# One block in lots of five tiles for a gated graph stage's end, three normalizations and a router; an eight-bank ring in the gated loop

**Profile.** How to read it: one execution, slowest core, us unless ns; L and a number is a source line. 1 busy time by engine, 2 the same in 40 slices (tenths; PEclk the granted TensorE clock), 3 DMA queues, 4 the chain that set the end, 5 groups by cost and what they waited for, 6 DMA issues and landing times. The chain is left out here.

```text
span 4962.2 us, 81157 instructions
## 1 busy us (share of the span) xinstructions
PE 3850.2 (78%) x18182; PEld 2763.5 (56%) x18183; DVE 2384.7 (48%) x6363; ACT 1103.4 (22%) x3038; POOL 1969.1 (40%) x2112
## 2 busy tenths in 40 slices
PE   3999956739988278299999995757999999943593
PEld 2666634527666256165665653434777777742362
DVE  6777781365554223300000004135888888895122
ACT  2777731100000222000000001112222222322120
POOL 2777746777776557300000000231443444411314
PEclk7999968855556689599999996558999999975796
DMA  6878700043332221455444452323444444412213
GB/s 207 242 218 218 214 20 20 3 140 105 105 105 75 95 79 61 110 141 143 139 136 141 136 144 78 101 69 123 126 129 126 127 130 124 129 43 107 85 63 94
DMA packets 365873, 577.12 MB, mean 116 GB/s; under 512 B 123210, under 2 KB 238069, under 8 KB 365237
## 3 DMA queue, kind: packets, MB, share of 16 engines
q0 software_dynamic: 112752, 288.59, 20.0%
q1 hardware_dynamic: 252004, 285.98, 19.9%
q10 hardware_dynamic: 992, 1.08, 0.1%
HBM read 469.82 MB, written 105.61 MB: 116 GB/s over the span
## 5 line engine op out<-in xcount | busy, mean ns | idle before, releaser
L767 POOL DMA_INDIRECT eg_rows<-t_edge,src_i x416 | 394.2, 948 | 651.0 <-DVE eg_pre L1436 469.3
L1016 PE MATMUL ps<-sum_hot,sum_rows 128*128 128x128 f32 x1664 | 466.4, 435 | 149.2 <-DVE sum_hot L986 108.5
L1202 PE MATMUL ps<-cv_cells,xn 128*128 128x384 f32 (+2 forms) x1600 | 535.4, 492 | 1.3 <-DMA cv_cells<-t_cells 1.3
L1874 PE MATMUL ps<-f_w,featT 128*128 (+1 forms) x1680 | 516.4, 439 | 19.0 <-issue 9.4
L255 POOL DMA_INDIRECT t_cells<-times_seen,cell x416 | 413.4, 994 | 224.1 <-issue 123.9
L1016 PEld LDWEIGHTS ps<-sum_hot,sum_rows 128*128 128x128 f32 x1664 | 359.6, 303 | 256.0 <-issue 234.8
L1913 DVE TENSOR_TENSOR featT<-ps,f_b 128x256 f32<-128x256 f32 (+2 forms) x391 | 170.1, 435 | 626.3 <-PE ps L1874 587.6
L767 POOL DMA_INDIRECT ag_rows<-t_att,src_i x416 | 407.6, 980 | 147.8 <-issue 119.8
L1301 DVE SCALAR_TENSOR_TENSOR cv_h<-ps,dinv,cv_b 128x256 f32<-128x256 f32 x75 | 36.3, 484 | 856.1 <-PE ps L1243 856.1
L767 POOL DMA_INDIRECT sum_rows<-t_row,src_i x416 | 394.7, 949 | 129.7 <-issue 122.9
L1562 POOL IOTA f_iota<- 128x32 f32 x4 | 0.6, 156 | 1121.2 <-ACTq L1559 964.4
(11 more groups left out here) (361 smaller groups left out, 6282.3 us busy)
## 6 DMA issues: line engine op xcount, KB each, us to landing
cv_cells<-t_cells SPq DMA_DIRECT2D x225, 384.0 KB, 3.2
cv_cells<-t_cells SPq DMA_DIRECT2D x75, 448.0 KB, 3.4
t_cells<-zeros SPq DMA_DIRECT2D x17, 1664.0 KB
ag_trow<-t_dst SPq DMA_DIRECT2D x104, 256.0 KB
stage<-t_disp SPq DMA_DIRECT2D x168, 128.0 KB, 2.0
t_back<-featT POOLq DMA_DIRECT2D x168, 128.0 KB
t_cells<-zeros POOLq DMA_DIRECT2D x8, 1664.0 KB
eg_eaT<-in_edge_attr SPq DMA_DIRECT2D x208, 64.0 KB, 2.2
```

The costliest lines, as they stand in the source:

```text
L767: nc.gpsimd.indirect_dma_start(out=rows[:, j, :], out_offset=None, in_=table, in_offset=bass.IndirectOffsetOnAxis(ap=src_i[:, n:n + 1], ax ...
L1016: mm = nc.tensor.matmul(ps[:, j % BANKS, k * EC:(k + 1) * EC], lhs, hot[:, j, :], start=True, stop=True)
L1202: mm = nc.tensor.matmul(ps[:, bank(q, k, half), 0:at.stop - at.start], source(l)[:, s, k * 128:(k + 1) * 128], cells[:, n % CR, at], start ...
L1874: mm = nc.tensor.matmul(ps[0:P, MB(l), 0:out_w], inT[l][0:w, j % R, k, :], weights(e, k), start=(k == 0), stop=(k == kk - 1))
```

**Starting point.**

| | us |
|---|---|
| median of 3 runs | 4961.23 (4959.35 to 4962.22) |
| profiled execution, its own time | 4965.05 |
| its span | 4962.2 |
| TensorE busy in the span | 3850.2 (78%) |
| VectorE busy | 2384.7 (48%) |
| ScalarE busy | 1103.4 (22%) |
| GpSimd busy | 1969.1 (40%) |

**Reference program.**

```python
# x is the residual; _layernorm has no gamma and beta
def _L3_gnn_ref(x, edge_index, edge_attr, W1, b1, W2, b2, Wg, bg, gamma, beta):
    src, dst = (edge_index[0], edge_index[1])
    ei = jnp.concatenate([x[src], edge_attr], axis=-1)
    core = jnp.maximum(ei @ W1 + b1, 0.0) @ W2 + b2
    gate = jax.nn.sigmoid(ei @ Wg + bg)
    msg = gate * core
    agg = jax.ops.segment_sum(msg, dst, num_segments=x.shape[0])
    out = agg + x
    mu = jnp.mean(out, axis=-1, keepdims=True)
    var = jnp.var(out, axis=-1, keepdims=True)
    return (out - mu) * jax.lax.rsqrt(var + EPS) * gamma + beta

def _L3_ffn_ref(x, gamma, beta, Wr, br, W1, b1, W2, b2):
    xn = normalized(x) * gamma + beta                   # 8 experts, 2 of them for each node
    logits = jnp.einsum('bsd,de->bse', xn, Wr) + br
    top_vals, top_idx = jax.lax.top_k(logits, K)
    w = jax.nn.softmax(top_vals, axis=-1)
    ...                                                 # y = sum of w * (gelu(xn W1 + b1) W2 + b2)

x = x + _L3_gnn_ref(_layernorm(x, axis=-1), edge_index, edge_attr_64, ...)
x = x + _L3_ffn_ref(_layernorm(x, axis=-1)[None], ...)[0]
```

**Modification.** In the gated loop, chunk j of eight keeps one PSUM bank for all four of its products, the attribute products of four chunks are issued together, the other parts run fewer chunks ahead, and the one-hot matrices are made by ScalarE (Relu(1 - 2 (iota - target)^2)) instead of VectorE (is_equal). The sums are no longer cleared: they begin with the turned normalized rows that `featT` already holds, so nothing is added afterwards. `sums_to_xn`, n8, n9, n10 and `route` are replaced by one block, `finish_gated`, that goes through five lots of five tiles; n9 and n10 become one normalization, since the second of two has the same mean and a known deviation. Gamma and beta of the expert layer are applied to turned rows, per partition, as ScalarE evicts them: in `finish_gated` for the router and in `expert_tiles` for the experts' rows, which are now sent out without them.

```diff
+    def lot_of(i):
+        return range(RING * i, RING * (i + 1))
+
+    def moments(chain, i, src):
+
+        lot = slice(RING * i, RING * (i + 1))
+        var, diff, m2, mean = (small[:, k, lot] for k in range(4))
+        for t in lot_of(i):
+            chain.mark(nc.vector.bn_stats(stats[:, t, :], src(t)))
+        chain.wait()
+        chain.mark(nc.vector.tensor_tensor(diff, stats[:, lot, 1], stats[:, lot, 4], ALU.subtract))
+        chain.mark(nc.vector.tensor_tensor(m2, stats[:, lot, 2], stats[:, lot, 5], ALU.add))
+        chain.wait()
+        chain.mark(nc.vector.scalar_tensor_tensor(var, diff, D / 4.0, diff, ALU.mult, ALU.mult))
+        chain.mark(nc.vector.scalar_tensor_tensor(mean, diff, -0.5, stats[:, lot, 1], ALU.mult, ALU.add))
+        chain.wait()
+        nc.vector.tensor_tensor(var, var, m2, ALU.add).then_inc(g.var_ready.sem, 1)
...
+    def deviation(act, i, done, twice=False):
...
+        lot = slice(RING * i, RING * (i + 1))
+        grow, plus = ((1.0 + EPS) / D, eps2) if twice else (1.0 / D, eps1)
+        act.wait_ge(g.var_ready.sem, g.var_ready.at(done + 1))
+        nc.scalar.activation(small[:, 4, lot], small[:, 0, lot], ACT.Sqrt, bias=plus[:], scale=grow).then_inc(g.sd_ready.sem, 1)
...
+    def scales(dve, chain, i, done, offset=True, by=None):
...
+        mean, sd, rstd, nb = (small[:, k, lot] for k in range(3, 7))
+        dve.wait_ge(g.sd_ready.sem, g.sd_ready.at(done + 1))
...
+        if offset:
+            nc.vector.scalar_tensor_tensor(nb, mean, -1.0, rstd, ALU.mult, ALU.mult).then_inc(g.scaled.sem, 1)
...
+    def row_of(act, t, src, lots_done):
+
+        if t % RING == 0:
+            act.wait_ge(g.scaled.sem, g.scaled.at(lots_done + 1))
+        nc.scalar.activation(xn[:, t, :], src(t), ACT.Identity, bias=small[:, 6, t:t + 1], scale=small[:, 5, t:t + 1]).then_inc(g.xn_copied.sem, 1)
...
                     def attr_products(n, i, j, first):
-                        if j % 2:
+                        if j % ER:
                             return
-                        hold_pe(store[j // 2], 16 * i + 16)
-                        if not (first and j < 2):
-                            pe.wait_ge(g.gpre_done.sem, g.gpre_done.at(n))
-                        for c in range(2):
-                            for h in range(2):
-                                r = slice(h * DE, (h + 1) * DE)
-                                mm = nc.tensor.matmul(ps[:, PB + h, c * D:(c + 1) * D], eaT[r, j // 2, :], w1g[r, c * D:(c + 1) * D], start=True, stop=True)
-                                if c == 1:
-                                    mm.then_inc(g.pre_ready.sem, 1)
+                        if not first:
+                            pe.wait_ge(g.added.sem, g.added.at(n - GE + ER + 1))
+                        for pair in range(j // 2, j // 2 + ER // 2):
+                            hold_pe(store[pair], 16 * i + 16)
+                            for c in range(2):
+                                for h in range(2):
+                                    r = slice(h * DE, (h + 1) * DE)
+                                    mm = nc.tensor.matmul(ps[:, 2 * pair + h, c * D:(c + 1) * D], eaT[r, pair, :], w1g[r, c * D:(c + 1) * D], start=True, stop=True)
+                                    if c == 1:
+                                        mm.then_inc(g.pre_ready.sem, 1)
 
...
                     def turn_pre(n, i, j, first):
                         hold_pe(g.gpre_done, n + 1)
-                        if not (first and j < 2):
-                            hold_pe(g.relu_done, n - 1)
                         for k in range(KD):
-                            mm = nc.tensor.transpose(ps[:, HB + j % 2, k * EC:(k + 1) * EC], pre[:, j, k * 128:(k + 1) * 128], ident[:])
+                            mm = nc.tensor.transpose(ps[:, j, k * EC:(k + 1) * EC], pre[:, j, k * 128:(k + 1) * 128], ident[:])
                         mm.then_inc(g.tile_ready.sem, 1)
 
...
                     def core(n, i, j, first):
                         pe.wait_ge(g.relu_done.sem, g.relu_done.at(n + 1))
-                        if not (first and j < 2):
-                            pe.wait_ge(g.msg_done.sem, g.msg_done.at(2 * n - 3))
                         for k in range(KD):
-                            mm = nc.tensor.matmul(ps[:, CB + j % 2, 0:D], rT[:, j, k, :], w2[:, k, :], start=(k == 0), stop=(k == KD - 1))
+                            mm = nc.tensor.matmul(ps[:, j, 0:D], rT[:, j, k, :], w2[:, k, :], start=(k == 0), stop=(k == KD - 1))
                         mm.then_inc(g.core_ready.sem, 1)
 
...
                     def agg(n, i, j, first):
                         pe.wait_ge(g.msg_done.sem, g.msg_done.at(2 * n + 2))
-                        pe.wait_ge(g.one_hot.sem, g.one_hot.at(n + 1))
-                        if not (first and j < 2):
-                            pe.wait_ge(g.added.sem, g.added.at(n))
+                        if j % ER == 0:
+                            pe.wait_ge(g.one_hot.sem, g.one_hot.at((GE // ER) * i + j // ER + 1))
                         for k in range(KD):
-                            mm = nc.tensor.matmul(ps[:, AB + j % 2, k * EC:(k + 1) * EC], msg[:, j, k * 128:(k + 1) * 128], hot[:, j, :], start=True, stop=True)
+                            mm = nc.tensor.matmul(ps[:, j, k * EC:(k + 1) * EC], msg[:, j, k * 128:(k + 1) * 128], hot[:, j, :], start=True, stop=True)
                         mm.then_inc(g.agg_ready.sem, 1)
-                    steps(pe, NCH, GE, [(6, attr_products), (4, turn_pre), (2, core), (0, agg)])
+                    steps(pe, NCH, GE, [(2, turn_pre), (1, core), (0, agg), (4, attr_products)])
...
+                    def one_hots(n, i, j, first):
+
+                        if not first:
+                            hold_act(g.agg_ready, n - GE + 1)
+                        last = nc.scalar.activation(hot[:, j, :], iota[:], ACT.Square, bias=dloc[:, bass.ds(n, 1)], scale=-1.0)
+                        if j % ER == ER - 1:
+                            last.then_inc(g.act_step.sem, 1)
+                            lot = hot[:, j - ER + 1:j + 1, :]
+                            hold_act(g.act_step, (GE // ER) * i + j // ER + 1)
+                            nc.scalar.activation(lot, lot, ACT.Relu, bias=1.0, scale=-2.0).then_inc(g.one_hot.sem, 1)
+                    steps(act, NCH, GE, [(2, relu), (2, gate), (6, one_hots)])
...
-                    nc.vector.memset(featT[:], 0.0).then_inc(g.added.sem, 1)
+                    nc.vector.memset(featT[:, :, N:N + EC], 0.0).then_inc(g.added.sem, 1)
...
-                        nc.vector.tensor_tensor(pre[:, s, :], ps[:, PB + j % 2, :], rows[:, j, :], ALU.add).then_inc(g.gpre_done.sem, 1)
-                        if not first:
-                            dve.wait_ge(g.agg_ready.sem, g.agg_ready.at(n - GE + 1))
-                        nc.vector.tensor_scalar(hot[:, s, :], iota[:], dloc[:, bass.ds(n, 1)], None, ALU.is_equal).then_inc(g.one_hot.sem, 1)
+                        nc.vector.tensor_tensor(pre[:, s, :], ps[:, j, :], rows[:, j, :], ALU.add).then_inc(g.gpre_done.sem, 1)
...
                         dve.wait_ge(g.msg_done.sem, g.msg_done.at(2 * n + 1))
                         dve.wait_ge(g.gate_done.sem, g.gate_done.at(n + 1))
...
-                    steps(dve, NCH, GE, [(6, gpre), (2, message), (0, add)])
+                        nc.vector.tensor_tensor(f, f, ps[:, j, 0:KD * EC].rearrange("p (k t) -> p k t", k=KD), ALU.add).then_inc(g.added.sem, 1)
+                    steps(dve, NCH, GE, [(3, gpre), (1, message), (0, add)])
...
-    def sums_to_xn():
-
-        def use(dve, n, j, c0):
-            nc.vector.tensor_tensor(tile_of(xn, n), tile_of(xn, n), ps[0:P, j, 0:D], ALU.add).then_inc(g.chain.sem, 1)
-        tiles([], [], turn_back(False), use, 1)
-
+        g.act_step.passed(NCH // ER), g.one_hot.passed(NCH // ER)
+
+    def finish_gated(gcol, bcol, wr, br, L, E, iota_e):
+
+        with ExitStack() as c:
+            gb = sb("fg_gb", [P, 2, D], F32, c)
+            part = sb("fg_part", [P, RING, D], F32, c)
...
+                def _(pool):
+                    nc.gpsimd.iota(iota_e[:], [[1, 32]], base=0, channel_multiplier=0, allow_small_or_imprecise_dtypes=True)
+                    pool.wait_ge(g.loaded.sem, g.loaded.at(16 * NL))
+                    for i in range(NLOT):
+                        x = xres[:, RING * i:RING * (i + 1), :]
+                        nc.gpsimd.tensor_tensor(x, x, gb[:, 1:2, :].to_broadcast([P, RING, D]), ALU.add).then_inc(g.pool_step.sem, 1)
...
+                    def sums_back(i):
+                        for j, t in enumerate(lot_of(i)):
+                            if i > 0:
+                                pe.wait_ge(g.msg_done.sem, g.msg_done.at(t - RING + 1))
+                            for k in range(KD):
+                                mm = nc.tensor.transpose(ps[:, j, k * 128:(k + 1) * 128], featT[:, k, P * t:P * (t + 1)], ident[:])
```

(163 more changed lines are left out.)

4 lines of the change are left out of this document (1 added, 3 removed).

**Estimate beforehand.** It took TensorE and VectorE, neither free, to bound the gated loop and mostly VectorE the stage's end. Savings of 45 us in the loop and 75 us at the end gave 4841 us, range 4800 to 4885.

**Outcome.** Run time went down by 2.3%.

The changed kernel takes 4848.43 us (median of 4, 4846.67 to 4849.28) beside 4961.73 us of the kernel before on the same chip (median of 4): a ratio of 0.9772, 95% interval 0.9755 to 0.9789, or 113 us less. The forecast was 4841 us.

What follows compares the result with a forecast made beforehand.

Steps and rivals of the forecast that it cites:

- 75 us for the end: Stage's end, last add to logits: one block of 71 us replaces 146 us, saving 75 us.
- 45 us for the loop: Gated loop: 0.11 us saved per chunk over 416 chunks, 45 us in all.
- wait for a bank pair: Gated loop: 39.8 of TensorE's 45.1 idle us in 700 precede attribute products; a bank per chunk removes this.
- 0.11 us a chunk: Gated loop: saving kept per chunk, from at most 0.15 us, against shorter leads and bursts of products.
- VectorE's lower load: Gated loop: one-hots, 329 ns, leave VectorE for ScalarE, so its load falls to about 1.7 us per chunk.
- The doubt about the leads: Gated loop rival: engines wait in turn, 2.65 us per chunk, costing 139 us; about 5025 us; chance of slower 0.03.
- 71 us long: Stage's end: length of the new block, made of VectorE's work, loads, tail and waits, where it was 146 us.
- 52 us of VectorE's work in five lots: Stage's end: two statistics passes, two scaling passes and five lots of small steps, hiding turning, rows and logits.
- 7 us of loads: Stage's end: loads at the start of the new block, about 7 us.
- 8 us of tail: Stage's end: the last lot's tail, 8 us.
- 4 us of waits: Stage's end: waits in the new block, 4 us.
- further eviction per tile: Experts: one more eviction per tile on ScalarE, counted as nothing.

**Why the prediction was nearly right, point by point.**

**The main cause.** The kernel became 113 us faster, and with the old gated loop put back into the changed kernel 44 of them are lost (4892.35 beside 4848.43 us): about 68 us come from the single block at the stage's end and 44 us from the loop. In the profiles the end fell from 146.1 to 79.8 us and the loop from 983.8 to 940.5 us. At the end, 51 of the 66 us come from fewer passes and blocks; in the loop, TensorE no longer stands idle before the attribute products (45.1 us in 700 before, 0.0 after). The forecast had 75 us for the end and 45 us for the loop, 4841 us in all.

**The loop, forecast 45 us, measured 43.3.** The forecast said that TensorE's idle time was the wait for a bank pair before the attribute products, and that a bank per chunk would end it. In the changed kernel these products wait for nothing, and a chunk takes 2.218 instead of 2.315 us. With the bank per chunk kept and the one-hots given back to VectorE the loop still was 26.4 us shorter than the old one; with the old bank pairs and the one-hots on ScalarE it was 6.0 us longer. So the bank per chunk, with the bursts and shorter leads that come with it, is the cause, and the lighter VectorE adds 16.9 us only on top of it; the runs do not part the banks from their order. The forecast did not price the two apart, and its 0.11 us a chunk was a choice between nothing and 0.15, not a sum, so that it came so near is partly luck. It named VectorE's lower load as a help beside the banks; alone it is none. In the old order the one-hots' 85 us in 600 that left VectorE came back as VectorE's waits for TensorE (79.7 us, 6.2 before): by the code, the products waited for two additions, the second of these stood behind a message, and the message needed a core that TensorE ran after the products before, so VectorE waited in that ring with or without one-hots to make.

**The doubt about the leads.** The forecast feared that VectorE would run out of cores in the burst of four chunks' products, and at worst lose 139 us. It does run out, 0.95 us once in four chunks, but VectorE is busy only 78 of 100 us and has room for it. TensorE, busy 96.7 of 100 us, shows why the gain stayed at 0.097 us a chunk, under the 0.15 that its idle time allowed: it got a smaller wait in place of the old one, 20.1 us in 600 (0.074 us a chunk) before it turns the added rows, 14.0 of them for VectorE's additions, while its own work fell only from 2.17 to 2.14 us a chunk. When VectorE also makes the one-hots, its wait for cores shrinks to 22.4 us in 600 instead of 64.5: the burst's gap takes up most of them, and TensorE's wait before the turning grows to 27.0.

**The end, forecast 71 us long, measured 79.8.** The forecast added 52 us of VectorE's work in five lots, 7 us of loads, 8 us of tail and 4 us of waits; the last three it gave without a row. This is the term that was mis-sized, by 9 us, and its parts were off in both directions. The loads took 5.6 us instead of 7, the five lots' own work 47 instead of 52 and the tail 9.6 instead of 8. The 4 us of waits were 17.5: 9.3 us that VectorE lost beside GpSimd's additions of beta, which the forecast put at nothing, and 8.2 us in which it waited for TensorE to turn the next sums. That the total came within 9 us is partly luck, since 6 us too much stood against 15 too little. Both losses are shown. Without the five additions of beta the end took 70.5 us and the kernel 4838.01; with the sums turned in the middle of the rows instead of after them it took 71.3 us and the kernel 4839.01.

GpSimd works on the residual for 14.4 us, five operations of 2.92 us. In that time three of VectorE's five steps with two inputs in SBUF and five numbers a partition took 1.16, 2.73 and 2.73 us (0.17 us otherwise), and the five scalings that read two SBUF tensors took 5.23 us instead of 2.07. Each of the three ended within 0.03 us of the end of one of GpSimd's additions (4357.59 beside 4357.56, 4360.43 beside 4360.41, 4363.27 beside 4363.25 us). The other two of the five steps came right behind a held-up one, as one addition ended and the next began, and took 0.15 us; of the scalings the first two were held up, 1.03 and 3.09 us, and the three after the last addition took 0.47 each. The statistics that read PSUM (1.76 us, 1.76 without GpSimd) and the scaling of a PSUM tile (2.04 and 2.04) lost nothing. The Trainium skill states this in "SBUF — State Buffer", section "SBUF: two separate sides": the port pair that VectorE and GpSimd share is "an exclusive lock, not a bandwidth split", which whoever starts first keeps for the whole instruction, and a VectorE operation with two SBUF inputs needs it against a GpSimd operation that reads SBUF. The trace agrees: all steps that were held up have two inputs in SBUF, and a step of 0.17 us that comes as an addition begins lasts nearly as long as it, 2.73 beside 2.92 us.

**What made the end short.** The forecast put it down to fewer passes and to hiding turning, rows and logits behind them, without weighing the two. VectorE's busy time in the stretch fell from 108.9 to 55.5 us. With the overlap taken away the end takes 95.4 us, so 51 of the 66 us are there without hiding anything of the rows, their turning and the logits: the fused passes, the sums that need no extra addition, one normalization less, one block instead of six; the runs do not split these further. The overlap gives the other 15.6 us; it hides 24 us of the last chain (the wait for the logits is 8.5 instead of 32.6 us) and pays 8.2 back for the order on TensorE.

**The experts.** Their further eviction per tile was counted as nothing. From the logits to the end both profiles have 416.2 us.

**What to carry to other kernels.**

When two engines wait on each other in a ring, find the ring before taking work off one of them: moving the one-hots off VectorE made the loop 6 us longer with the old banks and 17 us shorter with the new. This fused block gained first by the passes it saves (51 of 66 us), and giving its in-order TensorE the next lot's input before the last lot's output was worth 8.5 us more. Before work goes to GpSimd, see whether VectorE runs short steps with two SBUF inputs beside it: here 14.4 us of additions that looked free cost 9.3 us.

**What the runs showed of the hardware that was not expected.**

A VectorE instruction on five numbers a partition took 2.73 us beside GpSimd's additions and 0.17 us without them; it ended when the neighbour's instruction did, whatever its own length. In the profile such an instruction counts as busy, not as waiting, so the loss shows only when the same line is compared from lot to lot.
